# Attention stage of layer 1: another order of ScalarE's, TensorE's and DVE's work, with small chains of DVE interleaved

**Trace summary.** The page is one execution under the profiler, slowest core; times in us unless marked ns, Lnnn a source line. Parts: engine busy times, 40 slices in busy tenths (PEclk is TensorE's granted clock), DMA queues, the critical chain, the costliest instruction groups (busy, mean ns, idle before and its releaser), DMA issues.

```text
span 1278.3 us, 17034 instructions
## 1 busy us (share of the span) xinstructions
PE 1062.9 (83%) x4796; PEld 785.6 (61%) x4796; DVE 903.4 (71%) x2728; ACT 614.6 (48%) x1199; POOL 639.9 (50%) x583
## 2 busy tenths in 40 slices
PE   4999999978889999999765479999278863999990
PEld 3777777646666777777544267777156652777770
DVE  6888877868887887887544357777469863677774
ACT  4445444444444445444311046766256630666663
POOL 2555555533324555555457715655404675356661
PEclk9999999989998999999855579999689985999995
DMA  9940000000000000000001357674410114676736
GB/s 318 417 191 1 0 0 0 1 0 1 1 1 1 1 1 0 0 0 0 1 33 49 115 198 245 217 246 156 123 34 20 37 43 141 217 244 208 245 115 212
DMA packets 44855, 122.47 MB, mean 96 GB/s; under 512 B 8240, under 2 KB 21168, under 8 KB 38896
## 3 DMA queue, kind: packets, MB, share of 16 engines
q1 hardware_dynamic: 34800, 100.92, 22.2%
q0 software_dynamic: 9984, 20.73, 5.2%
HBM read 30.92 MB, written 42.27 MB: 57 GB/s over the span
## 4 chain that ended last, share of the span: by engine, by line
PE 35%; DVE 12%; POOL 11%; DMA 8%; issue 7%; ACT 6%; DVEq 0%; POOLq 0%; ACTq 0%; SPq 0%
PE bank L775 8%; PE bank L776 7%; PE bank L777 7%; DMA y_rows<-ysb,to_row 6%; POOL slot_rows L489 6%; POOL y_rows L509 5%; PE bank L781 3%; PE bank L838 2%; DVE lo L1756 1%; PE bank L1021 1%; ACT work L653 1%; DVE xn L1217 1%; DMA y_pairs<-y_rows 1%; DVE work L1464 1%; PE bank L1116 1%
## 5 line engine op out<-in xcount | busy, mean ns | idle before, releaser
L454 POOL TENSOR_TENSOR lo<-work,hi 128x512 fp32r<-128x512 f32 (+1 forms) x176 | 226.1, 1284 | 234.3 <-ACT hi L584 234.2
L509 POOL DMA_INDIRECT y_rows<-ysb,to_row x184 | 186.4, 1013 | 162.1 <-DVE ysb L1725 118.2
L584 ACT ACTIVATE hi<-work 128x512 fp32r<-128x512 f32 (+1 forms) x176 | 111.1, 631 | 115.5 <-DVE work L1415 115.2
L775 PE MATMUL bank<-xh,w_high 128*128 128x512 f32 (+1 forms) x352 | 155.8, 443 | 1.7 <-ACT work L590 1.5
L489 POOL DMA_INDIRECT slot_rows<-row,pos x128 | 125.1, 977 | 60.3 <-issue 34.6
L590 ACT ACTIVATE work<-bank 128x512 f32<-128x512 f32 (+1 forms) x176 | 102.7, 593 | 107.3 <-PE bank L777 107.3
L1400 DVE TENSOR_TENSOR work<-work,bank 128x512 f32<-128x512 f32 (+1 forms) x176 | 120.1, 683 | 47.1 <-ACT work L590 38.8
L1756 DVE TENSOR_TENSOR lo<-work,hi 128x512 fp32r<-128x512 f32 x184 | 126.8, 691 | 21.8 <-ACT hi L655 18.1
L776 PE MATMUL bank<-xl,w_high 128*128 128x512 f32 (+1 forms) x352 | 140.0, 398 | 0.0
L777 PE MATMUL bank<-xh,w_low 128*128 128x512 f32 (+1 forms) x352 | 140.0, 398 | 0.0
L653 ACT ACTIVATE work<-bank,staged 128x512 f32<-128x512 f32 x184 | 129.6, 705 | 8.4 <-PE bank L777 8.1
(11 more groups left out here) (220 smaller groups left out, 2367.3 us busy)
## 6 DMA issues: line engine op xcount, KB each, us to landing
staged<-experts SPq DMA_DIRECT2D x46, 1028.0 KB, 5.0
slot_rows<-row SPq DMA_DIRECT2D x1, 19008.0 KB, 51.5
xg<-slot_rows SPq DMA_DIRECT2D x46, 264.0 KB, 4.0
y_pairs<-y_rows SPq DMA_DIRECT2D x16, 512.0 KB, 5.1
experts_raw<-w_all SPq DMA_DIRECT2D x2, 2048.0 KB, 14.0
y_rows<-ysb,to_row POOLq DMA_INDIRECT x184, 2.4
w_raw<-w_all SPq DMA_DIRECT2D x4, 520.0 KB, 7.4
slot_rows<-row,pos POOLq DMA_INDIRECT x128, 2.3
```

The lines of the kernel that those rows point to most:

```text
L454: nc.gpsimd.tensor_tensor(lo[0:M, n, :], work[0:M, 1, n, :], hi[0:M, n, :].bitcast(F32), ALU.subtract).then_inc(s_ul, 1)
L509: nc.gpsimd.indirect_dma_start(y_rows[:], bass.IndirectOffsetOnAxis(to_row[:, t % 4, b:b + 1], 0), ysb[:, t % 2, b, :], None).then_inc(m_s ...
L584: A(hi[0:M, n, :], work[0:M, 1, n, :], ACT.Copy).then_inc(s_uh, 1)
L775: MM(dst, w_hi, x_hi, start=start, stop=False)
```

**Timings so far.**

| | before |
|---|---|
| time, median of 3 runs | 1278.23 us (1277.23 to 1283.66) |
| time of the profiled execution | 1280.07 us |
| its span | 1278.3 us |
| TensorE, DVE, ScalarE, GpSimd busy, share of the span | 83%, 71%, 48%, 50% |
| mean granted TensorE clock | 0.902 |
| first row sent in the stage, last one sent | 973.61 us, 1078.04 us |

**Computes.**

```python
x = x + 0.5 * L0_ffn(layernorm(x))            # 16 experts, all computed
x = x + L0_attn(layernorm(x))
x = x + 0.5 * L0_ffn(layernorm(x))
x = x + 0.5 * L1_ffn(layernorm(x))            # 8 experts, top 2: rows are gathered by expert
x = x + L1_attn(layernorm(x))                 # <- the stage that is changed
x = x + 0.5 * L1_ffn(layernorm(x))            # its routing overlaps the stage before

def L1_attn(x, Wq, bq, Wk, bk):               # sequences of 256 tokens
    q = x @ Wq.T + bq;  k = x @ Wk.T + bk
    attn = softmax(q @ k.T / sqrt(128))
    attn = eye(256) + attn
    attn = attn - mean(attn, axis=-1)
    return attn @ x

def L1_ffn(x, ...):
    h = gelu(x @ Wr1.T + br1)                 # routing: 64 hidden
    w, idx = top_k(softmax(h @ Wr2.T + br2), 2)
    return sum over the two experts e of w_e * (gelu(x @ W1[e].T + b1[e]) @ W2[e].T + b2[e])
```

**Change tried.** ScalarE: in step n it evicts keys and queries first and then does the routing's gelu of the group before (q - 1), where it did the gelu of q at the end of the step; the exponential table is loaded again right behind the gelu. The scaling of the expert results moves ahead of the copy of xT for the next group. TensorE: the routing's transposes and the scores come ahead of the routing's logits and the transposes of the attention weights. DVE: norm statistics in turns with the routing's norm, then the maximum, then the choice in turns with the norm's tiles, then the attention weights in turns with the placing, then the update, then the next statistics in turns with the combine. A chain in turns issues one step, then the other chain issues one. (`all_of` runs a chain to its end; `in_turns(a, b)` takes a step of a, a step of b, and so on, till both are at their end.)

```diff
--- before.py
+++ after.py
@@ -234,7 +234,7 @@
         m_hid, m_ge, m_lg, m_mask, m_rank, m_pos = (sem("m_" + n) for n in ("hidden", "gelu_r", "logits", "mask", "rank", "pos"))
         m_rows = [sem(f"m_rows_sent{b}") for b in range(ROW_RING)]
         m_ids, m_live, m_to = sem("m_row_ids"), sem("m_live_slots"), sem("m_result_rows")
-        m_ys, m_sofar, m_cnt, m_tile, m_below, m_exp, m_share = (sem("m_" + n) for n in ("y_scaled", "so_far", "counts", "tile_list", "below", "exp", "shares"))
+        m_y0, m_ys, m_sofar, m_cnt, m_tile, m_below, m_exp, m_share = (sem("m_" + n) for n in ("first_added", "y_scaled", "so_far", "counts", "tile_list", "below", "exp", "shares"))
         m_w = [sem(f"m_staged{b}") for b in range(STAGES)]
         m_xg = [sem(f"m_gathered{b}") for b in range(XG_RING)]
         m_sc = [sem(f"m_scattered{p}") for p in (0, 1)]
@@ -717,6 +717,9 @@
                     A(attn[:, 0, 2 + p, :], bank[2 + p][:], ACT.Identity, bias=cst("bk1")).then_inc(a1["kT"], 1)
                     act.wait_ge(a1["q"], n + 1)
                     A(attn[:, 0, p, :], bank[p][:], ACT.Identity, bias=cst("bq1")).then_inc(a1["qT"], 1)
+                    if n >= 3:
+                        route_gelu(GROUPS + n - 3, bank[3 - p])
+                        A(warm[:], ones[:, 0:2], ACT.Exp)
                     if second:
                         transposed(n - 1, 1 - p)
                     else:
@@ -734,24 +737,22 @@
                         ins = A(work[:, p, j // 2, cols], bank[4 * (j // 2) + p][:, cols], ACT.Exp,
                                 bias=mx[:, p, j:j + 1], scale=INV, accum_out=rsum[:, p, j:j + 1])
                     ins.then_inc(a1["e"], 1)
+                    if n + 2 < GROUPS:
+                        scale_y(0, n + 2)
                     if norm and second:
                         ahead1(n + 1, 1 - p)
-                    if n + 2 < GROUPS:
-                        scale_y(0, n + 2)
-                    if n >= 2:
-                        route_gelu(GROUPS + n - 2, bank[2 + p])
-                        if norm:
-                            A(warm[:], ones[:, 0:2], ACT.Exp)
 
                 scale_y(0, 0)
                 scale_y(0, 1)
                 ahead1(0, 0)
                 for n in range(GROUPS):
                     step(n, n % 2, n > 0, n < GROUPS - 1)
-                transposed(GROUPS - 1, (GROUPS - 1) % 2)
-                for n in (GROUPS, GROUPS + 1):
-                    route_xT(GROUPS + n - 2, bank[6 + n % 2])
-                    route_gelu(GROUPS + n - 2, bank[2 + n % 2])
+                for n in (GROUPS, GROUPS + 1, GROUPS + 2):
+                    route_gelu(GROUPS + n - 3, bank[3 - n % 2])
+                    if n == GROUPS:
+                        transposed(GROUPS - 1, (GROUPS - 1) % 2)
+                    if n < GROUPS + 2:
+                        route_xT(GROUPS + n - 2, bank[6 + n % 2])
 
             front0(0, 0, 0, 0)
             act.wait_ge(s_small2, 32)
@@ -1130,6 +1131,14 @@
                     p, q = n % 2, GROUPS + n - 2
                     if 1 <= n < GROUPS:
                         start_a1(n, p)
+                    elif n == 0:
+                        ahead(a1, 1, 1)
+                    if 2 <= n < GROUPS + 2:
+                        route_T(q, bank[6 + p])
+                    if n < GROUPS:
+                        if n >= 4:
+                            pe.wait_ge(m_pos, q - 1)
+                        scores(n, p)
                     if n >= 3:
                         pe.wait_ge(a1["e"], min(n, GROUPS))
                         if n > GROUPS:
@@ -1140,14 +1149,6 @@
                             pe.wait_ge(m_xT, q)
                             pe.wait_ge(m_ge, q)
                         weights_T(n - 1, 1 - p)
-                    elif n == 0:
-                        ahead(a1, 1, 1)
-                    if n < GROUPS:
-                        if n >= 4:
-                            pe.wait_ge(m_pos, q - 1)
-                        scores(n, p)
-                    if 2 <= n < GROUPS + 2:
-                        route_T(q, bank[6 + p])
                     if n >= 3:
                         route_rank(q - 1, bank[5 - p])
                     if 2 <= n < GROUPS + 2:
@@ -1217,6 +1218,15 @@
                     last = V.tensor_scalar(to[:, j:j + 1, 0:D], src(j), mv[:, p, j, 0:1], rstd[:, p, j:j + 1],
                                            ALU.subtract, ALU.mult)
                 return last
+
+            def normed_steps(src, p, to, done):
+                for j in range(TILES):
+                    last = V.tensor_scalar(to[:, j:j + 1, 0:D], src(j), mv[:, p, j, 0:1], rstd[:, p, j:j + 1],
+                                           ALU.subtract, ALU.mult)
+                    if j < TILES - 1:
+                        yield
+                last.then_inc(done, 1)
+                yield
 
             def stats(ch, m, g, p):
                 yield from variance(ch, lambda j: tile_of(g, j), p)
@@ -1380,7 +1390,7 @@
                 plus_eps(p).then_inc(a1["ve1"], 1)
                 yield
                 dve.wait_ge(a1["rstd1"], n + 1)
-                normed(lambda j: tile_of(n, j), p).then_inc(a1["xn"], 1)
+                yield from normed_steps(lambda j: tile_of(n, j), p, xn[:, p], a1["xn"])
 
             def some(steps, n):
                 for _ in range(n):
@@ -1525,51 +1535,86 @@
                 mch.need()
 
             def route_head(q):
+                all_of(head_steps(q))
+
+            def head_steps(q):
                 p = 2 + q % 2
                 for j in range(TILES):
                     last = V.bn_stats(st[:, p, j, :], tile_of(q % GROUPS, j))
-                then(last)
+                mch.mark(last)
+                yield
+                mch.need()
                 for j in range(TILES):
                     last = V.bn_aggr(mv[:, p, j, :], st[:, p, j, :])
-                then(last)
+                mch.mark(last)
+                yield
+                mch.need()
                 plus_eps(p).then_inc(m_ve, 1)
+                yield
 
             def route_norm(q):
+                all_of(norm_steps(q))
+
+            def norm_steps(q):
                 b = q % ROW_RING
                 dve.wait_ge(m_rstd, q + 1)
                 if q >= ROW_RING:
                     dve.wait_ge(m_rows[b], 16 * 2 * TILES * (q // ROW_RING))
                     dve.wait_ge(m_T, q - ROW_RING + 1)
-                normed(lambda j: tile_of(q % GROUPS, j), 2 + q % 2, row[:, b]).then_inc(m_xn, 1)
+                yield from normed_steps(lambda j: tile_of(q % GROUPS, j), 2 + q % 2, row[:, b], m_xn)
 
             def route_choose(q, src):
+                all_of(choose_steps(q, src))
+
+            def choose_steps(q, src):
                 g, p = q % GROUPS, q % 2
                 dve.wait_ge(m_lg, q + 1)
                 for j in range(TILES):
                     last = V.max(top[:, g * TILES + j, :], src[:, j * 32:j * 32 + E1])
-                then(last)
+                mch.mark(last)
+                yield
+                mch.need()
                 for j in range(TILES):
                     last = V.max_index(top_at[:, j, :], top[:, g * TILES + j, :], src[:, j * 32:j * 32 + E1])
-                then(last)
+                mch.mark(last)
+                yield
+                mch.need()
                 V.tensor_copy(row[:, q % ROW_RING, :, D].bitcast(U32), ids[:, g * TILES:(g + 1) * TILES])
                 V.tensor_copy(row[:, q % ROW_RING, :, D + 1].bitcast(U32), top_at[:, :, 0]).then_inc(m_ids, 1)
-                then(V.tensor_copy(top_f[:].rearrange("p (j k) -> p j k", j=TILES), top_at[:, :, 0:2]))
+                mch.mark(V.tensor_copy(top_f[:].rearrange("p (j k) -> p j k", j=TILES), top_at[:, :, 0:2]))
+                yield
+                mch.need()
                 iota = cst("iota").rearrange("p (n e) -> p n e", e=E1)
-                then(V.tensor_tensor(chosen[:].rearrange("p j k e -> p (j k) e"), iota,
-                                     top_f[:].unsqueeze(2).broadcast_to([P, 2 * TILES, E1]), ALU.is_equal))
-                ins = V.tensor_tensor(mask[:, p], chosen[:, :, 0, :], chosen[:, :, 1, :], ALU.add)
-                ins.then_inc(m_mask, 1)
+                mch.mark(V.tensor_tensor(chosen[:].rearrange("p j k e -> p (j k) e"), iota,
+                                         top_f[:].unsqueeze(2).broadcast_to([P, 2 * TILES, E1]), ALU.is_equal))
+                yield
+                mch.need()
+                V.tensor_tensor(mask[:, p], chosen[:, :, 0, :], chosen[:, :, 1, :], ALU.add).then_inc(m_mask, 1)
+                yield
                 dve.wait_ge(m_mask, q + 1)
-                then(V.tensor_reduce(in_group[:], mask[:, p].rearrange("p j e -> p e j"), AX_X, ALU.add))
+                mch.mark(V.tensor_reduce(in_group[:], mask[:, p].rearrange("p j e -> p e j"), AX_X, ALU.add))
+                yield
+                mch.need()
```

(56 more changed lines are left out.)

**Outcome.** Run time went up by 3.5%.

The changed kernel takes 1321.91 us (median of 4 runs, 1319.05 to 1331.98) against 1278.05 us of the kernel before (4 runs): ratio 1.0348, interval 1.0286 to 1.041, slower by 44 us. The prediction said slower, 1293 us, with 1301 us as the upper end of its range.

A forecast was written before the change was run, and what follows sets the result against it. The prediction took GpSimd's queue to bound the attention stage while routing rows are sent. It summed 12 + 5 + 2 - 3 = 16 us, taken as 15 for overlapping waits: 1293 us, range 1283 to 1301.

The forecast's parts named there:

- GpSimd's loop holds the stage: Attention stage while routing rows are sent: GpSimd's queue, eight sends and two powers a group, binds, not DVE's summed work.
- its gap grows from 2.9 to 6.9 us: GpSimd between power and first send: choosing about 2.6 us, rank 1.0, placing about 2.4, to first send 0.8.
- 4 us over 15.5: Mid-stage groups, which start 15.5 us apart before: the longer GpSimd gap adds 4 us to each.
- this adds 12 us in three groups: Three groups in the attention stage: GpSimd's gap costs 4 us more in each, 12 us.
- the first pos comes only 2 us later: Start of the sends: the first pos waits for scores, maximum and exponentials, 2 us.
- the last attention group costs 5 us: Last attention group: norm through placing in series, some 11 us, so pos arrives about 5 us after earlier sends are out.
- the tail without attention wins 3 us: Tail without attention: 3 us faster, since norm no longer waits behind choosing.
- table loads and gelu leave the path from xT to the scores: Between xT and scores: two table loads of 1.28 us and gelu leave the path, but finish into the wait for GpSimd.
- The case for a faster kernel: ACT, TensorE and DVE loop binds; removing 3.9 us shortens five groups by 2 us each, to 1268 us; faster: 0.14.

**Why the direction was right and the size wrong.**

**The main cause.** The new orders put work in series that used to overlap, in two loops of nearly equal length, and a group went from 15.54 to 20.47 us (mean of three). The first loop: TensorE does the routing's transposes ahead of the scores and so waits 2.94 us a group for DVE's routing norm; DVE has its maximum ahead of the choice and waits 3.83 us for those scores; choice, rank, hidden layer and update follow. The second: GpSimd's power frees the norm's tiles, these stand in turns with the choice, and the positions that GpSimd needs for its sends come behind the attention weights' tiles. Moving the transposes back brought 8.9 us, running the choice ahead of the norm's tiles and the placing ahead of the weights, each whole, 8.1 us, both together 28.4 of the 44 us, and with both a group takes 15.33 us. That the two gains add up to more than their sum fits two loops that hide each other, but TensorE's clock also rose from 0.83 to 0.90 and 1.00 when both were undone, and no run parts the two.

**That GpSimd's loop holds the stage and its gap grows from 2.9 to 6.9 us.** Half right. For the kernel before it was not so: its chain from 990 to 1020 us has no piece of GpSimd and runs through ScalarE, TensorE and DVE. The loop that was named does grow: with the transposes moved back it is the chain, and its gap measures 7.46 us. That this is near 6.9 us is in part luck: the ranking's products took 2.35 us there, at the lower clock, where 1.0 us was counted, and choosing and placing took 0.7 us less than counted (the terms as written add up to 6.8). Running choice and placing whole, which shortens this loop alone, gives back 8.1 of the 44 us. In the changed kernel itself the gap is 8.0 to 8.5 us, as the other loop is longer: a group takes 20.47 us where 4 us over 15.5 were forecast. The prediction did follow norm, transposes, scores, maximum and choice in series, but only for the last attention group; it did not see that they close a ring with hidden layer and update in every group.

**That this adds 12 us in three groups, and the first pos comes only 2 us later.** The three groups took 15.6 us more. The 2 us are the single term that failed most. The ring of TensorE and DVE needs no row to be sent, so it holds from the third group on: the copies of xT lie 19.95 us apart (949.74 to 969.69) where they lay 13.00 us apart, before any send. The first send comes 12.1 us later in the stage, against the 2 us of the forecast. With the transposes alone moved back behind the scores it comes 4.7 us later than before, with choice and placing whole as well 0.4 us: here the runs show the cost.

**That the last attention group costs 5 us and the tail without attention wins 3 us.** The first was too small, the second had the wrong sign. The forecast gave 5 us more for the last attention group and 3 us less for the tail. From the fourth group's first send to the last one it is 13.8 us more, where 2 us were forecast: the step into the last attention group's send takes 7.6 us more, and the two gaps between the groups after it 3.5 and 3.0 us more (16.16 and 17.29 us, against 12.69 and 14.31). The chain of the changed kernel there:

```profile
1074.28 1.05 POOL rstd L435
...
1075.36 1.29 DVE row L1224 x4
...
1076.69 0.88 PE bank L782 x4
1077.57 1.52 PE bank L923 x8
...
1079.11 0.40 DVE top L1573 x4
...
1085.22 0.96 POOL slot_rows L489
```

The choice (1079.11) now stands behind power, norm, transposes and logits; before, choosing came ahead of the norm and the logits ahead of the transposes. With the transposes behind the scores, and choice and placing whole, 8.5 us more than before still lie in this stretch, of the 11.2 us more that the stage then takes. The two gaps between groups, 6.5 us longer in the changed kernel, are 1.6 us longer (13.12 and 15.47 us) with the DVE part of the change alone, and 3.5 us longer (15.72 and 14.77 us) with ScalarE's part and the scores first, DVE as before. So neither part makes the whole by itself; no run undid the tail's order alone, and its cause is read from the chain.

**That table loads and gelu leave the path from xT to the scores.** Right, and it brought nothing in the changed kernel: the scores then waited for the transposes in the ring. The case for a faster kernel, that the loop through ScalarE, TensorE and DVE is what binds, had the kernel before right (the loads and gelu of 3.5 us, 1006.68 to 1010.17, are on its chain); it failed because the new order made that loop longer. DVE's chains in turns also did what they were built for (its busy time in the stage fell by 6 us) and none of it reached the end.

**What the prediction left out: TensorE's clock.** It counted products at full clock. In the changed kernel the mean granted clock of a group is 0.83, against 0.89 to 1.00 in the kernel before. After its 2.94 us idle TensorE does the four transposes in 1.11 us, where they take 0.66 us, and the scores start at the lower of its two levels, 1.2 GHz, too: from the first transpose to the maximum's start it is 3.8 us, against 0.66 + 1.97 us at full clock. From the hidden layer's product to the end of the products for the update it is 5.5 us (1025.10 to 1030.59), against 3.9 us at full clock (1000.55 to 1004.43). So, by an estimate from these rows, some 2.8 of the 5.8 us by which a group exceeds a group of the kernel before at full clock (14.65 us) are products on the path at the lower level. In the kernel with choice and placing whole the same order took 20.33 us at 0.83 and 17.03 us at 1.00, 3.3 us apart. The Trainium skill, in TensorE: Matmul & The Clock Gate, "Why this matters for your kernels", warns that TensorE's clock drops after idle gaps between bursts of matmuls. The transposes at the lower level behind 2.94 us of idle time agree; but in the kernel with choice and placing whole 2.94 us of idle time were also followed by transposes at full clock (0.66 us), so in these runs the pause alone does not settle it.

**What to carry to other kernels.**

When engines with a fixed order each get a new order, write the ring down: for each engine what stands ahead of the instruction that another engine waits for, round to where one started, with the row's duration beside each. Less busy time on one engine (DVE, 6 us over this stage) gains nothing if its waits move into that ring. Where two rings have nearly one length, undoing one part at a time shows little for each (8.9 and 8.1 us here); only a kernel with both undone (28.4 us) shows the size. Ask it of the edges of the loop too, before the first send and in the last groups: most of what the forecast missed lay there. Small chains in turns suit chains of which no other engine is waiting for the end; where one is (positions for the sends, the mask for the rank product), run that chain whole and first; here this was tried for choice and placing together, not for each. The Trainium skill, in Trainium Architecture — The Big Picture, "What this means for kernel authors", says that the engines run independently until a semaphore ties them; the ring here, with its waits of 2.94 us for the norm and 3.83 us for the scores, is made of such ties.

**What the runs showed of the hardware.**

At the lower of TensorE's two levels the products on the path took about twice as long: the scores 1.97 us at full clock and 3.65 us in a group of the kernel before at the lower level, the hidden layer's product 1.0 us and 1.90 us. In the kernel with ScalarE's new order, the scores ahead of the logits and DVE's order of before, the same products, without a wait between them, took 10.1 us in a group with a mean granted clock of 0.75, against 6.0 us in a group at 1.00 of the kernel before.

What TensorE did before the clock fell was not the same everywhere. In the changed kernel the lower level followed 2.94 us of idle time. In the kernel before, the scores of 3.65 us had no idle time over 1.26 us before them in their group. And 2.94 us of idle time in the kernel with choice and placing whole were followed by products at full clock. The runs show what the clock costs, not what sets it.

GpSimd's sends stayed at 0.95 to 1.14 us, as a rule with 0.3 us between them, in the kernel before and the changed one, whatever the others did.
